# Scoring the first two pairs of heads of a cross-attention directly from K and Q

## The edit

The first two pairs (heads in rows 0 to 127 of the first projection) are scored by fp32 matmuls of 32 rows from K (`k_direct`) and Q (`q_direct`, zero outside the head), without slots; the mask is added by TensorE with an identity and the maximum by a 32-row matmul with -1. The columns of the mask are no longer loaded but turned by TensorE from its rows and copied by ScalarE. The lead goes from four pairs to two, and the mask is added by VectorE from the third pair on. The bias of V is added by TensorE and V copied by ScalarE; the last steps of K's split and three of four `head_rows` move to GpSimd; the load of `rows` and of the second attention's weights comes after the slots; the warming matmuls of this stage are gone.

```diff
@@ NarrowKV
     def tensor_v(self, pe):
...
             ins = pe.matmul(self.banks[1][:, k * P:k * P + P], c.ctxT[:, k * P:k * P + P], self.w[:, 2, :],
-                            start=True, stop=True, skip_group_check=True)
+                            start=True, stop=self.layer > 0, skip_group_check=True)
+            if self.layer == 0:
+                ins = pe.matmul(self.banks[1][:, k * P:k * P + P], c.ones[0:1, :], c.bv_row[0:1, :], start=False, stop=True,
+                                skip_group_check=True)
...
+    def scalar_full(self, act):
+        act.wait_ge(*s["ch"].at(1))
+        act.activation(c.k_direct, self.banks[0][:, :], ACT.Identity, bias=c.bqk[:, 1:2]).then_inc(s["k_full"].sem, 1)
...
+    def gpsimd_split(self, pool):
+        pool.wait_ge(*s["ch"].at(1))
+        pool.tensor_copy(self.parts[:, 1, :], self.rest[:, :]).then_inc(s["ch"].sem, 1)
+        pool.wait_ge(*s["ch"].at(2))
+        pool.tensor_tensor(self.parts[:, 2, :], self.rest[:, :], self.parts[:, 1, :], ALU.subtract).then_inc(s["split"].sem, 1)
@@ NarrowAttention
-        return self.biased and (i % 2 != 0 or i % 8 == 6) or self.masked and i >= 4 * self.lead and i % 4 != 0
+        return self.biased and (i % 2 != 0 or i % 8 == 6) or self.masked and i >= 4 * self.direct and i % 4 != 0
...
+    def direct_scores(self, pe, b, hf):
+        if b == 0 and hf == 0:
+            pe.wait_ge(*c.mcol_done.at(2))
+            pe.wait_ge(*self.kv.s["k_full"].at(1))
+            pe.wait_ge(*s["q_direct"].at(1))
+        for k in range(2):
+            if b > 0:
+                pe.wait_ge(*s["exped"].at(2 * hf + k + 1))
+            pe.matmul(self.direct_bank(hf, k)[:, :], c.identb[:, :], c.mcol[:, 2 * hf:2 * hf + 2, :], start=True, stop=False, skip_group_check=True)
+        for kk in range(2):
+            kc = 2 * hf + kk
+            for k in range(2):
+                j = 2 * b + k
+                r = slice(PART_ROWS * j, PART_ROWS * j + PART_ROWS)
+                pe.matmul(self.direct_bank(hf, k)[:, kk * S:kk * S + S], c.k_direct[r, kc * P:kc * P + P], c.q_direct[r, :],
+                          start=False, stop=False, skip_group_check=True)
+
+    def direct_shift(self, pe, b, hf):
+        if hf == 0:
+            pe.wait_ge(*s["slots_cp"].at(b + 1))
+        for k in range(2):
+            j = 2 * b + k
+            r = slice(PART_ROWS * j, PART_ROWS * j + PART_ROWS)
+            pe.matmul(self.direct_bank(hf, k)[:, :], c.minus[r, :], over(c.rows_direct[r, :], 2), start=False, stop=True,
+                      skip_group_check=True).then_inc(s["s2"].sem, 1)
+
+    def direct_turn(self, pe, b):
+        if b == 0:
+            pe.wait_ge(*self.kv.s["v_cp"].at(1))
+            pe.wait_ge(*c.direct_made.at(3))
+        pe.wait_ge(*s["m_ready"].at(b + 1))
+        for k in range(2):
...
+            for q in range(QC):
+                ins = pe.matmul(self.turn_bank(b)[r, q * P:q * P + P], c.m_wide[:, q, j, :], c.identb[:, :], start=True, stop=True,
+                                skip_group_check=True)
+        ins.then_inc(s["m_tr"].sem, 1)
+
+    def turn_mask(self, pe):
+        pe.wait_ge(*c.mrow_done.at(QC))
...
+                ins = pe.matmul(c.ps[4 + kc // 2][:, at:at + P], c.mrow[:, q, kc * P:kc * P + P], c.identb[:, :], start=True, stop=True,
+                                skip_group_check=True)
...
+    def tensor_direct(self, pe, project_values):
+        self.leading(pe, 0)
+        self.leading(pe, 1)
+        self.turn_mask(pe)
+        pe.wait_ge(*s["q_p0"].at(2))
+        project_values(pe)
+        self.leading(pe, 2)
+        self.direct_scores(pe, 0, 0)
+        self.direct_turn(pe, 0)
+        self.leading(pe, 3)
+        self.direct_shift(pe, 0, 0)
+        self.direct_scores(pe, 0, 1)
+        self.direct_shift(pe, 0, 1)
+        self.leading(pe, 4)
+        self.direct_turn(pe, 1)
+        self.direct_scores(pe, 1, 0)
+        self.direct_shift(pe, 1, 0)
+        pe.wait_ge(*s["slots_cp"].at(2))
+        self.leading(pe, 5)
+        self.leading(pe, 6)
+        pe.wait_ge(*s["maxed"].at(12))
+        pe.wait_ge(*c.picks.at(PART_SLOTS))
+        self.slots(pe, 2)
+        self.shifts(pe, 2)
+        self.direct_scores(pe, 1, 1)
+        self.direct_shift(pe, 1, 1)
+        pe.wait_ge(*s["slots_cp"].at(3))
+        self.leading(pe, 7)
+        pe.wait_ge(*s["exped"].at(8))
+        self.slots(pe, 3)
+        self.before_scores(pe)
+        self.pair_scores(pe, 2)
@@ tensor
-        for b in range(HP):
+        for b in range(self.direct, HP):
@@ scalar
+        if self.direct:
+            rows_out(0)
+            direct_exponentials(0, 0)
+            rows_out(1)
+            direct_exponentials(0, 1)
+            direct_exponentials(1, 0)
+            slots_out(2)
+            direct_exponentials(1, 1)
@@ vector_max: mask_columns and values_in leave VectorE
-            self.mask_columns(dve)
-            values_in(dve)
@@ main
-        at0 = NarrowAttention(c, 0, n0, kv0, lead=4)
+        at0 = NarrowAttention(c, 0, n0, kv0)
...
-                sp.dma_start(c.rows[:, :], dram["rows"].to_broadcast([P, NROWS])).then_inc(c.rows_in.sem, 16)
-                load(c.mcolraw, "mask_cols", m["mcol_in"])
                 kv0.sync_out(sp)
-                load(c.attn_w[1][:, :, :], "attn_w1", c.attn_w_in[1])
                 kv0.sync_in(sp)
                 kv0.sync_rest(sp)
+                sp.dma_start(c.rows[:, :], dram["rows"].to_broadcast([P, NROWS])).then_inc(c.rows_in.sem, 16)
+                load(c.attn_w[1][:, :, :], "attn_w1", c.attn_w_in[1])
...
                 n0.vector(dve)
+                for q in range(QC):
+                    at0.mask_rows(dve, q)
                 kv0.vector(dve)
```

More of the change, by code:

```diff
@@ L208, in __init__ @@
         super().__init__(core, f"kv{layer}", {"k_mm": 1, "v_mm": 1, "k_ev": 1, "ch": 2, "split": 1, "v_cp": 1, "kd_out": 16 * PARTS,
-                                              "ks_in": 16 * PARTS, "ks_rest": 16 * PARTS, "km": only, "km_in": 16 * only}, kind="kv")
+                                              "ks_in": 16 * PARTS, "ks_rest": 16 * PARTS, "km": only, "km_in": 16 * only,
+                                              "k_full": int(layer == 0)}, kind="kv")
         self.layer, self.banks, self.ks_free = layer, banks, ks_free
+        self.first = int(layer == 0)
         self.before, core.last_kv = core.last_kv, self
@@ L270, in vector @@
             chain(dve.tensor_tensor(self.rest[:, :], c.kfull[:, :], self.parts[:, 0, :], ALU.subtract))
+        if self.layer == 0:
+            return
         chain(dve.tensor_copy(self.parts[:, 1, :], self.rest[:, :]))
         dve.tensor_tensor(self.parts[:, 2, :], self.rest[:, :], self.parts[:, 1, :], ALU.subtract).then_inc(s["split"].sem, 1)
+    def gpsimd_split(self, pool):
+        s = self.s
+        pool.wait_ge(*s["ch"].at(1))
+        pool.tensor_copy(self.parts[:, 1, :], self.rest[:, :]).then_inc(s["ch"].sem, 1)
+        pool.wait_ge(*s["ch"].at(2))
+        pool.tensor_tensor(self.parts[:, 2, :], self.rest[:, :], self.parts[:, 1, :], ALU.subtract).then_inc(s["split"].sem, 1)
     def sync_out(self, sp):
@@ L291, in sync_in @@
             sp.wait_ge(*self.ks_free)
-        self.load(sp, slice(0, 1), s["ks_in"])
+        self.load(sp, slice(self.first, self.first + 1), s["ks_in"])
         if self.layer == 1:
@@ L297, in sync_rest @@
     def sync_rest(self, sp):
-        self.load(sp, slice(1, GROUP), self.s["ks_rest"])
+        self.load(sp, slice(self.first + 1, GROUP), self.s["ks_rest"])
     def load(self, sp, heads, signal):
@@ L309, with __init__ @@
 class NarrowAttention(Stage):
-    def __init__(self, core, layer, norm, kv, lead=2):
-        self.layer, self.norm, self.kv, self.lead = layer, norm, kv, lead
+    def __init__(self, core, layer, norm, kv):
+        self.layer, self.norm, self.kv, self.lead = layer, norm, kv, 2
         self.masked, self.biased = layer == 0, layer == 3
+        self.direct = 2 if layer == 0 else 0
         halves = 2 * HEADS
         super().__init__(core, f"attn{layer}", {
-            "q_mm": 1, "q_p0": 2, "qz": GROUP, "ch": 2, "q_split": 1, "s1": HEADS, "maxed": halves, "m_high": HP, "m_ready": HP, "m_tr": HP,
+            "q_mm": 1, "q_p0": 2, "qz": GROUP - 3 * (layer == 0), "qz_rest": 3 * (layer == 0), "q_direct": int(layer == 0), "ch": 2, "q_split": 1, "s1": HEADS, "maxed": halves, "m_high": HP, "m_ready": HP, "m_tr": HP,
             "slots_cp": HP, "s2": halves, "biased": self.dve_blocks(halves), "exped": halves, "pv": GROUPS, "u_cp": GROUPS, "u_tr": GROUPS,
@@ L360, in project_vector, with gpsimd_rows @@
         self.head_rows(dve, 0).then_inc(s["qz"].sem, 1)
+        if self.direct:
+            dve.wait_ge(*s["q_p0"].at(2))
+            dve.tensor_scalar(c.q_direct, c.qfull[:, :], c.own[:, 0:1], None, ALU.mult).then_inc(s["q_direct"].sem, 1)
+    def gpsimd_rows(self, pool):
+        s = self.s
+        for i in range(1, GROUP):
```

(143 more changed lines are left out.)

13 lines of the change are left out of this document (4 added, 9 removed).

## What the kernel has to compute

```python
x = x + _L0_xattn_ref(_layernorm(x), ctx, ctx, mask, Wq, bq, Wk, bk, Wv, bv, Wo, bo)
# inside:
query, key_, value = split_heads(q @ Wq + bq), split_heads(k @ Wk + bk), split_heads(v @ Wv + bv)
scores = einsum('bhqd,bhkd->bhqk', query, key_) / sqrt(8)
scores = where(mask == 0, -1e9, scores)
attn = softmax(scores)                       # over the 512 keys
out = einsum('bhqk,bhkd->bqhd', attn, value) @ Wo + bo
```

## Baseline

| what | value |
|---|---|
| time, median of 3 | 365.93 us |
| the profiled execution | 367.6 us, span of its slowest core (core 3) 365.6 us |
| spans of the 8 cores | 355.9 to 365.6 us |
| mean granted TensorE clock, core 3 / the others | 0.967 / 0.995 to 1.000 |
| PE / DVE / ACT / POOL busy on core 3 | 90% / 58% / 47% / 22% |

### Its profile

How to read it: one execution, slowest core, us unless ns; L and a number is a source line. 1 busy time by engine, 2 the same in 40 slices (tenths; PEclk the granted TensorE clock), 3 DMA queues, 4 the chain that set the end, 5 groups by cost and what they waited for, 6 DMA issues and landing times.

```text
span 365.6 us, 6408 instructions; the slowest of 8 cores (355.9 to 365.6 us)
## 1 busy us (share of the span) xinstructions
PE 330.4 (90%) x2386; PEld 197.1 (54%) x2386; DVE 212.9 (58%) x583; ACT 170.9 (47%) x350; POOL 81.0 (22%) x141
## 2 busy tenths in 40 slices
PE   7879988999989999899998897987889998899885
PEld 3335534334723443798994454554479964455363
DVE  3975664736457583564544768665632239996553
ACT  3126774464146685333343654444054524666351
POOL 3300101009120110020001276455136012000000
PEclk9987999999985799999999999999999999999999
DMA  7699972002796006100029000000230000000000
GB/s 161 164 169 369 273 269 73 1 2 55 149 237 236 2 15 149 41 1 2 0 82 379 2 0 2 0 2 0 95 116 1 3 0 2 0 2 3 0 2 14
DMA packets 10690, 28.08 MB, mean 77 GB/s; under 512 B 1627, under 2 KB 5284, under 8 KB 10276
## 3 DMA queue, kind: packets, MB, share of 16 engines
q1 hardware_dynamic: 10228, 26.83, 25.9%
q10 hardware_dynamic: 432, 0.85, 0.9%
HBM read 26.18 MB, written 1.44 MB: 76 GB/s over the span
## 4 chain that ended last, share of the span: by engine, by line
PE 61%; DVE 17%; issue 9%; ACT 5%; POOL 4%; DMA 3%; SPq 0%; POOLq 0%; DVEq 0%; ACTq 0%
PE ps L857 10%; PE ps L872 7%; PE ps L433 5%; DVE qfull L1375 4%; PE ps L451 4%; PE ps L114 3%; PE ps L1227 3%; PE ps L432 3%; PE ps L416 3%; PE ps L1210 3%; DVE mx L1362 2%; PE ps L1108 2%; PE ps L1104 2%; DVE sc L629 2%; DMA ks<-k_slots 2%
## 5 line engine op out<-in xcount | busy, mean ns | idle before, releaser
L619 DVE CUSTOM_DVE_ANT_0 junk<-ps,masks 128x512 bf16<-128x512 f32 x64 | 41.3, 687 | 17.3 <-PE ps L416 16.9
L576 ACT ACTIVATE pbuf<-ps 128x512 f32<-128x512 f32 x64 | 35.7, 595 | 21.4 <-PE ps L433 21.2
L857 PE MATMUL ps<-xn,weights_a 128*128 128x256 f32 x192 | 44.5, 381 | 0.8 <-ACT xn L199 0.5
L114 PE MATMUL ps<-identb 128*128 128x512 bf16 (+1 forms) x147 | 39.7, 394 | 2.5 <-DVE ps L1917 2.5
L433 PE MATMUL ps<-qs,ks 98*128 98x256 bf16 (+1 forms) x192 | 38.6, 297 | 0.7 <-ACT pbuf L576 0.4
L857 PEld LDWEIGHTS ps<-xn,weights_a 128*128 128x128 f32 x192 | 35.2, 190 | 5.3 <-ACT xn L199 0.6
L451 PE MATMUL ps<-pbuf,vs 128*9 128x256 f32 x384 | 28.8, 391 | 1.9 <-ACT pbuf L576 1.3
L1362 DVE TENSOR_REDUCE mx<-ps 128x1 f32<-128x512 f32 x32 | 20.6, 684 | 14.3 <-PE ps L1178 14.2
L891 ACT ACTIVATE pbuf<-ps,cols 128x256 f32<-128x256 f32 x32 | 15.1, 475 | 25.3 <-PE ps L857 23.9
L1318 ACT ACTIVATE pbuf<-ps 128x512 f32<-128x512 f32 x32 | 17.4, 595 | 19.2 <-PE ps L1210 19.2
L1350 POOL TENSOR_TENSOR sc<-pbuf 128x512 f32<-128x512 f32 x15 | 19.0, 1267 | 28.8 <-ACT pbuf L1318 27.8
(11 more groups left out here) (247 smaller groups left out, 567.3 us busy)
## 6 DMA issues: line engine op xcount, KB each, us to landing
weights_a<-in_ffn_w SPq DMA_DIRECT2D x8, 512.0 KB, 11.3
weights_a<-in_ffn_w SPq DMA_DIRECT2D x2, 2048.0 KB, 11.0
ks<-k_slots SPq DMA_DIRECT2D x9, 384.0 KB, 7.4
wide<-in_wide_w SPq DMA_DIRECT2D x1, 2048.0 KB, 23.2
weights_b<-in_ffn_w SPq DMA_DIRECT2D x4, 512.0 KB, 24.4
weights_a<-in_ffn_w1a SPq DMA_DIRECT2D x4, 512.0 KB, 9.0
weights_a<-in_ffn_w1b SPq DMA_DIRECT2D x4, 512.0 KB, 10.3
k_slots<-kparts SPq DMA_DIRECT2D x9, 128.0 KB, 2.2
```

What stands on the lines that cost most here:

```text
L114: pe.matmul(bank[:, 0:columns], core.identb[:, :], over(core.identb[:, :], columns // P), start=True, stop=True)
L576: act.activation(c.pT[g % 2][:, n % GROUP, 2 * hf:2 * hf + 2, :], scores, ACT.Exp).then_inc(s["exped"].sem, 1)
L619: dve.tensor_tensor_reduce(c.junk[:, k, :], c.ps[2 * (u % 2) + k][:, :], other[q], 1.0, -3.4e38, ALU.add, ALU.max, c.mx[:, q, n:n + 1]).th ...
L857: ins = pe.matmul(c.ps[i % 4][:, g * S:g * S + S], w[:, e, f * P:f * P + P], c.xnT[:, :], start=True, stop=True)
```

## Timing with the edit

New time over old: 1.0278, so slower.

The changed kernel takes 375.66 us, the median of 12 runs (370.7 to 410.59); the kernel before, run beside it 12 times, 365.68 us (360.58 to 378.72). The ratio is 1.0278 (95% interval 1.021 to 1.0345): slower by 2.8%. Both have disturbed runs, in which one die was at a lower clock; the ratio leaves them out.

The account below looks back on a forecast made before the run. The kernel was taken as held around the change by the transfer of K's slots, then TensorE, then VectorE's pace. 365.9 us less 3.4 to 4.5 us gave likeliest 362.0 us, range 356.5 to 367.5 us.

Parts of the forecast that it names:

- Real work in the gap should take away most of this fall: Wait for K's slots: direct scoring there removes most of core 3's fall to 0.50 clock from 27 to 31 us.
- The third pair starts at 25 to 26 us, 3 to 4 us ahead: End of the direct scores: begun about 13.5 us, with 6.1 us fp32 and 4 to 5 us wide bf16 matmuls.
- The fp32 matmuls themselves: Direct scores in the gap: 16 fp32 matmuls of 256 columns at about 0.38 us, 6.1 us.
- VectorE takes the pace from the third pair on: After 26 us: 16 maxima, 11.0 us, and 18 mask additions, 12.6 us; with 1.5 us of waits, ends at 51 us.
- there little is gained: Undisturbed cores: the last mask addition already ends about 3 us earlier than on core 3, so little gain.
- The slowest core of before pays for a fall of the clock in the gap: Core 3, 27 to 31 us: TensorE granted 0.50 of its clock, where core 6 had 1.00.
- The later one stays: Core 3's later clock fall, 0.89 from 58 to 120 us, is not removed by the change.
- The way to the other side: Opening without warming matmuls: short TensorE stops halve more cores' clocks, 4 us on top, about 370 us; slower by over 1%: 0.12.

## Afterwards

### Why the prediction was wrong

The forecast was 362.0 us, faster by 1%; measured were 375.66 us, slower by 2.8% than the kernel before (365.68 us).

**The main cause.** TensorE ran at half clock (0.50, the 1.2 GHz level) from 12 to 17 us until 39 to 45 us, on all eight cores, in a stretch where its work sets the end. Seven cores of its profile took 366.7 to 368.5 us, where seven of the kernel before took 355.9 to 358.8 us. With three warming matmuls put back at its start the same program gave 358.0 us on the four cores whose clock stayed at 1.000 and 366.8 to 372.7 us on the four where it fell. The time is that of the slowest of eight, so one fallen core is enough. What kept the clock down is the kind of matmul. With the direct scores in bf16 and fillers of 32 rows put ahead of them it stayed down past 40 us (376.59 us); with fillers of 128 rows instead it came back at 21 to 25 us on five of six fallen cores (369.66 us). The Trainium skill, TensorE: Matmul & The Clock Gate, Part 1, says that "activity releases the throttle". The traces agree in so far as the kernel before, without its warming matmuls, was down to 0.50 with TensorE busy 1.11 of 4.00 us and had its clock back once the scores ran. They add that in the changed kernel core 5 stayed at 0.50 from 16 to 24 us while TensorE was busy 4.00 of 4.00 us by its records.

**"Real work in the gap should take away most of this fall": this step failed.** The gap is TensorE's wait for the slots of K, and the forecast took any work in it as what holds the clock. The gap had held full-array bf16 warming matmuls; in their place came mostly matmuls of 32 rows and, for V's bias, of one row. The fall became longer instead, 24 us or more on every core where it had been 4 and 7 us on two. With the stop of 1.6 to 2.1 us ahead of the new work filled by eight warming matmuls, seven of eight cores still lost the clock (370.95 us). Which of the thin matmuls starts the fall, V's bias or the others, was not tried.

**The third pair starts at 25 to 26 us, 3 to 4 us ahead: mis-sized.** At full clock it starts at 29.14 us with the three warming matmuls put back and at 27.64 us with the eight that fill the stop, which is 0.3 and 1.8 us ahead of a middling undisturbed core of the kernel before (29.41 us; the cores of one execution lie up to 2 us apart here). The forecast let the direct scores begin at 13.5 us. With the three warming matmuls they begin at 16.6 us: TensorE waits for the copies of K and Q until 11.5 us, and V's projection with its bias matmuls takes 3.1 us (13.41 to 16.5 us in the chain) where it took 1.16 us. With the stop filled they begin at 15.1 us. The forecast also had no waits between the steps: 1.26 us for a maximum at 24.8 us, 0.95 us for the exponentials at 28.7 us. The fp32 matmuls themselves were dearer in the forecast (6.1 us) than measured: four half pairs of 1.06 us, 4.2 us, at full clock.

**VectorE takes the pace from the third pair on, 23.6 us of work and 1.5 us of waits: the pace was right, the size 2 us too large.** At full clock the six pairs took 23.2 us from their first score to the end of the last mask addition (29.14 to 52.35 us, and again 27.64 to 50.85 us), against 25.1 us forecast and 21.2 us in the kernel before. The late start and the shorter stage all but cancel: the forecast had the last addition end at 51 us, and it ended at 52.35 and 50.85 us. That this mark came out near is luck. The kernel before ended it at 50.62 us on an undisturbed core, so nothing is gained there: cores that kept clock 1.000 took 357.8 to 358.2 us with the three warming matmuls and 356.7 to 357.6 us with the eight, against 355.1 to 358.1 us before. This part of the forecast ("there little is gained") held.

**The slowest core of before pays for a fall of the clock in the gap, and this is to be won: the cost was real, but the change made it larger.** On that core the third pair started at 33.15 us, 2 to 4 us behind the undisturbed ones. But a fall in the gap is dear only if it lasts: without any warming matmuls in this stage the kernel before took 367.58 us, 1.2% more, although the clock fell on all cores; with 98-row scores behind the gap it was back by 28 us on five of them, and these took 357.4 to 358.6 us.

**"The later one stays": this held.** The slowest core of the changed kernel's profile fell again, from about 111 to 131 us, as the slowest core before did at 107 to 124 us. That core took 374.3 us and the seven others 366.7 to 368.5 us, so a second fall is part of the time of the slowest core in both profiles; whether the change made it longer or more frequent is not shown.

**The way to the other side**, half clock on more cores through short stops, 4 us on top and about 370 us: slower by over 1% was given 0.12. It named the lost clock but laid it to the stops, and with the longest stop filled the clock still fell. It also put too low a price on it: 4 us on top, where the kernel took 10 us more.

### What to carry to other kernels

Before TensorE work is moved into a gap that warming matmuls hold open, ask how many rows of the array the new matmuls use. Here 32-row work kept TensorE busy but did not keep its clock, and the matmuls behind the fall took nearly twice as long (eight records of direct scores 2.00 us instead of 1.13 us). Read the granted clock in windows on every core, not the mean or the slowest core, and compare cores of one run: where some keep the clock they show what the structure is worth by itself. And a stage's new start is found by adding up its whole chain at its new place, waits and moved helpers (here V's bias) included, not by the sum of the matmuls that replace the old ones.

### What the runs showed of the hardware

- Full busy time at half clock: in the changed kernel TensorE of core 5 was busy 4.00 of 4.00 us in both windows from 16 to 24 us, at 0.50. The two records of one fp32 matmul of V's projection took 0.44 us before the fall and 0.80 us after it.
- 32-row matmuls on different rows of the array overlap: in the chain of the kernel before two of 512 columns take 0.32 us together, where three full-array ones of the same width take 0.65 us.
- Eight copies of one program do not agree on the clock: with identical code (the changed kernel with three warming matmuls put back) four cores stayed at 1.000 and four fell, at 12 to 17 us.
